# A two-layer graph attention kernel on eight cores: another order of work on ScalarE, GpSimd, VectorE and TensorE, and smaller last groups

**Profile.** One profiled execution on the slowest core, in us unless ns is written; L12 is line 12 of the kernel. 1 busy time (PEld: TensorE's weight loads), 2 busy tenths in 40 slices (PEclk: granted clock), 3 DMA queues, 4 the chain that ended last, 5 costly groups with the idle time before them and its releaser, 6 DMA issues.

```text
span 119.5 us, 2248 instructions; the slowest of 8 cores (114.4 to 119.5 us)
## 1 busy us (share of the span) xinstructions
PE 86.7 (73%) x729; PEld 72.7 (61%) x729; DVE 83.8 (70%) x409; ACT 52.9 (44%) x153; POOL 38.1 (32%) x63
## 2 busy tenths in 40 slices
PE   4936938989869777469568039999998999839400
PEld 4924636659648556248466037799977989639300
DVE  3485689859997649298421899999599976797500
ACT  4259968729697684531230002392074063063000
POOL 6088576201130277200058773332020210221000
PEclk9999595579999999986999965699999999995955
DMA  3998999899997029999999999999996400000030
GB/s 64 232 248 260 90 74 74 70 93 86 84 86 63 1 19 78 77 73 73 77 85 174 252 96 97 95 91 102 98 189 100 129 0 0 0 3 5 0 99 5
DMA packets 3857, 10.58 MB, mean 89 GB/s; under 512 B 530, under 2 KB 1298, under 8 KB 3712
## 3 DMA queue, kind: packets, MB, share of 16 engines
q0 software_dynamic: 2432, 7.70, 63.4%
q1 hardware_dynamic: 1408, 2.69, 8.5%
HBM read 27.79 MB, written 0.26 MB: 235 GB/s over the span
## 4 chain that ended last, share of the span: by engine, by line
PE 39%; DVE 27%; ACT 12%; issue 8%; POOL 5%; DMA 3%; DVEq 0%; ACTq 0%; POOLq 0%
PE acc L1287 14%; PE acc L1197 8%; PE acc L1270 5%; ACT arena L553 5%; PE acc L1305 4%; DVE stats L679 3%; DMA rows<-in_x 3%; DVE junk L715 3%; PE acc L1235 3%; PE acc L1186 3%; DVE fg L729 2%; ACT arena L606 2%; POOL rstd L406 2%; DVE meanvar L682 2%; PE acc L1172 1%
## 5 line engine op out<-in xcount | busy, mean ns | idle before, releaser
L1287 PE MATMUL acc<-gmat,arena 128*128 128x258 f16 x224 | 28.0, 285 | 0.0
L1287 PEld LDWEIGHTS acc<-gmat,arena 128*128 128x128 fp8e4 x224 | 22.5, 102 | 3.9
L1197 PE MATMUL acc<-gmat,arena 128*128 128x259 f16 x128 | 18.1, 302 | 3.5 <-issue 3.5
L1197 PEld LDWEIGHTS acc<-gmat,arena 128*128 128x128 fp8e4 x128 | 13.5, 107 | 7.1 <-issue 4.2
L610 ACT ACTIVATE arena<-acc 128x1024 uint16<-128x1024 uint16 x7 | 7.1, 1011 | 18.0 <-PE acc L1270 18.0
L1270 PE MATMUL acc<-ident_b,arena 128*128 128x128 bf16 x112 | 9.1, 243 | 8.1 <-DVE arena L861 7.7
L553 ACT ACTIVATE arena<-rows,nbias,rstd 128x128 f32<-128x128 f32 x32 | 13.6, 479 | 1.6 <-DVE nbias L693 1.6
L406 POOL TENSOR_TENSOR rstd<-veps,minus_half 128x4 f32<-128x4 f32 x8 | 8.2, 1027 | 18.1 <-DVE veps L684 18.0
L1270 PEld LDWEIGHTS acc<-ident_b,arena 128*128 128x128 bf16 x112 | 8.0, 112 | 9.0 <-DVE arena L861 8.1
L1186 PE MATMUL acc<-wl,arena 128*128 128x128 f32 x64 | 10.8, 319 | 3.7 <-ACT arena L527 3.0
L1186 PEld LDWEIGHTS acc<-wl,arena 128*128 128x128 f32 x64 | 9.1, 219 | 6.8 <-ACT arena L527 5.8
(11 more groups left out here) (165 smaller groups left out, 152.4 us busy)
## 6 DMA issues: line engine op xcount, KB each, us to landing
arena<-in_adj_own_t POOLq DMA_DIRECT2D x3, 512.0 KB, 16.9
rows<-in_x SPq DMA_DIRECT2D x1, 1024.0 KB, 9.7
rows<-in_x SPq DMA_DIRECT2D x2, 256.0 KB, 4.8
rows<-in_x SPq DMA_DIRECT2D x1, 512.0 KB, 7.4
arena<-in_adj_own_t POOLq DMA_DIRECT2D x2, 256.0 KB, 8.5
out<-outb SPq DMA_DIRECT2D x2, 128.0 KB, 1.9
wl<-in_w0ab SPq DMA_DIRECT2D x1, 193.0 KB, 3.9
wl<-in_w1all SPq DMA_DIRECT2D x1, 129.5 KB, 9.5
```

The costliest lines, as they stand in the source:

```text
L1197: mm = pe.matmul(acc[:, OWN_BANK + t, 0:2 * E1 + 1], mask_own[:, jb, t * P:(t + 1) * P], gmat0[:, jb, 0:2 * E1 + 1], start=(jb == 0), stop ...
L1287: mm = pe.matmul(acc[:, bank, 0:2 * E1], turned_f8[:, s, k, :, parity], gmat0[:, jb, 0:2 * E1], start=(jb == 0), stop=(jb == JB - 1))
```

**Starting point.**

- time, median of 3 runs: 121.11 us (120.9 to 122.14)
- profiled execution: 121.19 us; slowest core 2, span 119.5 us
- spans of cores 0 to 7: 117.1, 116.8, 119.5, 117.5, 117.3, 114.4, 118.0, 115.6 us
- granted clock of cores 0 to 7: 0.917, 0.931, 0.877, 0.904, 0.891, 0.953, 0.917, 0.917
- busy, core 2: PE 86.7, VectorE 83.8, ScalarE 52.9, GpSimd 38.1 us

**Task.**

```python
h = relu(layernorm(x))                       # x: 4096 x 128, adj: 4096 x 4096, about 2 neighbours a row
t = tanh(h @ W + b)                          # layer 0
e = (t @ a)[:, 0]
mask = (adj > 0) & (sum(t, axis=1) != 0)[None, :]
x = x + softmax_over(mask, e) @ (h @ W)
h = relu(layernorm(x))                       # layer 1
u = (h @ W1.T + b1) @ w + bw
v = (h @ W2.T) @ w
p = softmax(where(adj > 0, u[:, None] + v[None, :], NEG)) @ h
p = where(row has a neighbour, p, h)
x = x + 0.5 * p + 0.5 * h
```

**Change tried.**

- ScalarE: all four normalisations of unit b+2 come ahead of the high part of unit b (before: two ahead, two behind). The first slot copy comes ahead of the last high part.
- The three bias rows are copied by VectorE (before: by ScalarE, four times each; the matmul now reads one copy four times).
- TensorE: the first slot tile is transposed ahead of the own sums of units 6 and 7, and its first half is summed between them.
- GpSimd: the square root of the weight norms comes ahead of the second set of gathers; its consumers on VectorE (`centre`) come after the rows of group 0, and the look at the bounds comes after `weigh1(0)`.
- The groups of layer 1 are now slots (own), 2, 2, 1, 1, 1 (before: own, 2, 2, 2, 1). `keep_clock` has 14 transposes (before: 18).
- The accumulators of the second list and of the risk sum lie in another PSUM bank.

```diff
@@ -39,12 +39,13 @@
 OWN_AFTER = 2
 OUTSIDE = 4.0 * N
 
-GROUPS = (range(0, OT), range(OT, OT + 2), range(OT + 2, OT + 4), range(OT + 4, OT + 6), range(OT + 6, T1))
+GROUPS = (range(0, OT), range(OT, OT + 2), range(OT + 2, OT + 4), range(OT + 4, OT + 5), range(OT + 5, OT + 6),
+          range(OT + 6, T1))
 LAST = len(GROUPS) - 1
-LAYER1_AFTER = {2: (0,), 4: (1,), 5: (2,)}
+LAYER1_AFTER = {2: (0,), 4: (1,), 5: (2,), 6: (3,)}
 
 CLOCK_UP = 34
-CLOCK_LAST = 18
+CLOCK_LAST = 14
 
 E1 = D + 1
 GW = 2 * E1 + 2
@@ -159,7 +160,7 @@
         b0col = wl0[:, W_BCOL:W_BCOL + 1]
         wwcol = wl1[:, W_WW:W_WW + 1]
         bwcol = wl1[:, W_BW:W_BW + 1]
-        bias_parts = sb("bias_parts", [P, GT, D], BF16)
+        bias_parts = sb("bias_parts", [P, D], BF16)
         bhi = sb("bhi", [P, 2, D], BF16)
         brest = sb("brest", [P, 2, D], F32)
         wsq = sb("wsq", [P, D], F32)
@@ -231,15 +232,17 @@
         acc = ctx.enter_context(nc.psum_tensor("acc", [P, 8, GI], F32))
 
         pT = acc[:, 0, :]
-        LIST_BANK, PI_BANK, SLOT_BANK, OWN_BANK, RISK_BANK = 1, 2, 2, 4, 7
+        LIST_BANK, PI_BANK, SLOT_BANK, OWN_BANK, RISK_BANK = 1, 2, 2, 4, 3
+        LIST_B, RISK_AT = 264, 300
         pI = [acc[:, PI_BANK + n, :] for n in range(2)]
-        pFirst = [acc[:, n, 0:2] for n in (LIST_BANK, PI_BANK)]
-        pSteps = [acc[:, n, 8:8 + B_FB] for n in (LIST_BANK, PI_BANK)]
+        pFirst = [acc[:, n, c:c + 2] for n, c in ((LIST_BANK, 0), (PI_BANK + 1, LIST_B))]
+        pSteps = [acc[:, n, c + 8:c + 8 + B_FB] for n, c in ((LIST_BANK, 0), (PI_BANK + 1, LIST_B))]
         pListA = acc[:, LIST_BANK, 64:64 + A_TILES * (A_FB + 1)].rearrange("p (s j) -> p s j", j=A_FB + 1)
-        pListB = acc[:, PI_BANK, 128:128 + B_TILES * (B_FB + 1)].rearrange("p (s j) -> p s j", j=B_FB + 1)
+        pListB = acc[:, PI_BANK + 1, LIST_B + 64:LIST_B + 64 + B_TILES * (B_FB + 1)].rearrange("p (s j) -> p s j",
+                                                                                        j=B_FB + 1)
         pUV = acc[:, LIST_BANK, 255:255 + 2 * D + 1]
         pSq = acc[:, LIST_BANK, 256:256 + D]
-        pRisk = acc[:, RISK_BANK, 0:1]
+        pRisk = acc[:, RISK_BANK, RISK_AT:RISK_AT + 1]
         pTurn = [acc[:, n, :].bitcast(BF16) for n in range(2)]
         pTurnLong = acc[:, 0, :].bitcast(I32)
         pTurnWords = acc[:, 1, :].bitcast(U16)
@@ -258,8 +261,6 @@
         ones_ready = sem("ones_ready")
         lnscale_ready = sem("lnscale_ready")
         gones_ready = sem("gones_ready")
-        rest_ready = sem("rest_ready")
-        bias_zeroed = sem("bias_zeroed")
         bias_ready = sem("bias_ready")
         wsq_ready = sem("wsq_ready")
         wsq_summed = sem("wsq_summed")
@@ -493,13 +494,13 @@
             gather_slot(0)
             gather_slot(1)
             gather_slot(2)
+            pool.wait_ge(nrm_ready, 2)
+            pool.tensor_tensor(nrm[:, 2:4], nrm[:, 0:2], half[:], ALU.pow).then_inc(nrm_root, 1)
             pool.wait_ge(buffers_zeroed, 2)
             pool.wait_ge(idx_ready, 4)
             gather_rows(3)
             gather_slot(3)
             gather_rows(4)
-            pool.wait_ge(nrm_ready, 2)
-            pool.tensor_tensor(nrm[:, 2:4], nrm[:, 0:2], half[:], ALU.pow).then_inc(nrm_root, 1)
             gather_rows(5)
             gather_slot(4)
             for h in range(2):
@@ -544,45 +545,34 @@
                 act.wait_ge(fg_ready, b + 1)
                 act.activation(gmat0[:, GT * b:GT * b + GT, 0:E1], fg[:, b % 2, :, :], ACT.Copy).then_inc(hi_ready, 1)
 
-            def normalise(q, tiles):
+            def normalise(q):
                 act.wait_ge(nbias_ready, q + 1)
                 if q >= 2:
                     act.wait_ge(turned, q - 1)
-                for t in tiles:
+                for t in range(GT):
                     r = GT * q + t
                     act.activation(xh[:, q % 2, t, :], rows[:, r, :], ACT.Relu, bias=nbias[:, r:r + 1],
                                    scale=rstd[0][:, r:r + 1]).then_inc(xh_ready, 1)
 
-            def bias_row(n):
-                row = slice(32 * n, 32 * n + 1)
-                if n == 0:
-                    act.wait_ge(bias_zeroed, 1)
-                    act.wait_ge(w_landed, 16)
-                    part = b0row[row, :]
-                else:
-                    act.wait_ge(rest_ready, n)
-                    part = brest[row, n - 1, :]
-                act.activation(bias_parts[row, :, :], part.rearrange("p (o d) -> p o d", o=1).to_broadcast([1, GT, D]),
-                               ACT.Copy).then_inc(bias_ready, 1)
+            def copy_slots(s):
+                act.wait_ge(slots_turned, 2 * s + 2)
+                act.activation(turned_words[:, s, 1, :], pTurnWords, ACT.Copy, scale=8.0).then_inc(copied_act, 1)
 
             act.wait_ge(lnscale_ready, 1)
             act.activation(warm[:], lnscale[:], ACT.Exp)
-            bias_row(0)
-            normalise(0, range(GT))
-            bias_row(1)
-            bias_row(2)
+            normalise(0)
             copy_hT(0)
-            normalise(1, range(GT))
+            normalise(1)
             for b in range(UNITS):
                 make_tanh(b)
                 if b + 1 < UNITS:
                     copy_hT(b + 1)
                 make_exp(b)
                 if b + 2 < UNITS:
-                    normalise(b + 2, range(GT // 2))
+                    normalise(b + 2)
+                if b == UNITS - 1:
+                    copy_slots(0)
                 make_hi(b)
-                if b + 2 < UNITS:
-                    normalise(b + 2, range(GT // 2, GT))
 
             def make_exp1(group):
                 cols = columns_of(group)
@@ -605,11 +595,6 @@
                         mask, power = xmask[:, t - OT, D:XM], used_pow2[:, t - OT:t - OT + 1]
                     act.activation(scaled1[:, t, :], mask, ACT.Copy, scale=power).then_inc(scaled1_ready, 1)
 
-            def copy_slots(s):
-                act.wait_ge(slots_turned, 2 * s + 2)
-                act.activation(turned_words[:, s, 1, :], pTurnWords, ACT.Copy, scale=8.0).then_inc(copied_act, 1)
-
-            copy_slots(0)
             copy_slots(1)
             copy_slots(2)
             make_exp1(0)
@@ -630,10 +615,10 @@
             make_hi1(2)
             scale_masks(2, (1,))
             copy_slots(6)
-            make_exp1(3)
-            scale_masks(3, (0,))
-            make_hi1(3)
-            scale_masks(3, (1,))
+            for group in (3, 4):
+                make_exp1(group)
+                scale_masks(group, (0,))
+                make_hi1(group)
             make_exp1(LAST)
             scale_masks(LAST, (0,))
 
@@ -696,10 +681,15 @@
             def bias_rests():
                 dve.wait_ge(w_landed, 16)
                 link(dve.tensor_copy(bhi[:, 0, :], b0row))
-                dve.tensor_tensor(brest[:, 0, :], b0row, bhi[:, 0, :], ALU.subtract).then_inc(rest_ready, 1)
-                dve.wait_ge(rest_ready, 1)
+                link(dve.tensor_tensor(brest[:, 0, :], b0row, bhi[:, 0, :], ALU.subtract))
                 link(dve.tensor_copy(bhi[:, 1, :], brest[:, 0, :]))
-                dve.tensor_tensor(brest[:, 1, :], brest[:, 0, :], bhi[:, 1, :], ALU.subtract).then_inc(rest_ready, 1)
+                mark(dve.tensor_tensor(brest[:, 1, :], brest[:, 0, :], bhi[:, 1, :], ALU.subtract))
+
+            def bias_rows():
+                settle()
+                for n, part in enumerate((b0row, brest[:, 0, :], brest[:, 1, :])):
+                    row = slice(32 * n, 32 * n + 1)
+                    dve.tensor_copy(bias_parts[row, :], part[row, :]).then_inc(bias_ready, 1)
 
             def square_weights():
                 dve.tensor_tensor(wsq[:], w0_sb, w0_sb, ALU.mult).then_inc(wsq_ready, 1)
@@ -969,12 +959,13 @@
                                              in1=uprod[:, t, :], op0=ALU.mult, op1=ALU.add).then_inc(out_ready, 1)
 
             dve.memset(lnscale[:], float(np.log(W_SCALE))).then_inc(lnscale_ready, 1)
-            dve.memset(bias_parts[:], 0.0).then_inc(bias_zeroed, 1)
+            mark(dve.memset(bias_parts[:], 0.0))
             link(dve.memset(nrm[:], 0.0))
             dve.memset(slot_x[:, SKIPPED, :], 0.0).then_inc(buffers_zeroed, 1)
             x_stats(0)
             bias_rests()
             x_bias(0)
+            bias_rows()
             square_weights()
             x_stats(1)
             x_bias(1)
@@ -992,10 +983,8 @@
                     find_flags(1)
                 if b == 3:
                     find_flags(2)
-                if b == 6:
-                    find_flags(4)
-                if b == 7:
-                    find_flags(5)
+                if b >= 5:
+                    find_flags(b - 1)
                 weigh(b)
                 if b + 3 < UNITS:
                     x_bias(b + 3)
@@ -1012,24 +1001,22 @@
                 if b == 4:
                     reach_slots(0, A_FB)
                     list_slots(0, A_FB)
-            find_flags(6)
```

(77 more changed lines are left out.)

**Estimate beforehand.** TensorE's idle time and full transfer engines were taken to bound the middle almost equally. 1.0 + 2.2 - 0.8 + 0.7 gave about 3 us on core 2; the slowest core should fall about 2.2 us, to 118.9 us, range 116.4 to 121.4.

**Effect.** The kernel now needs 2.0% more time.

The changed kernel takes 123.65 us (median of 4 runs, 122.43 to 124.52) against 121.16 us for the kernel before beside it. The ratio is 1.020, with a 95% interval of 1.012 to 1.028: it is slower, where I had forecast 118.9 us and faster. The profiled execution took 123.36 us; its slowest core is core 6 with 121.6 us.

A forecast was written before the change was run, and what follows sets the result against it.

The forecast's parts named there:

- TensorE's idle 5.3 us ahead of the slot tiles: Mid-kernel, core 2: the new order removes most of TensorE's idle 5.3 us, worth about 1 us; the rest becomes gather waits.
- The gathers and turns would come 2 to 2.5 us earlier: Middle of the kernel: an earlier first list brings gathers and turns forward 2 to 2.5 us, counted as 2.2 us.
- The early part: Before the first list: ScalarE sheds 0.62 us bias rows and a 0.87 us wait; half counted, about 2 us gained.
- The tail: Last three tiles on VectorE: singles take 15.0 us against 11.0 plus a 1.7 us wait, a net 0.8 us loss.
- fewer transposes: Tail: four fewer clock transposes, at 0.2 us each, win 0.7 us.
- the overlap with earlier sums: Tail: sums ending earlier give back 1.5 us of the 2.3 us VectorE loses to single tiles.
- The strongest way to the other side: Slot tiles to end: gather waits lower TensorE's clock, sums lengthen, singles stack up, 122.6 us; slower overall given 0.13.

**Why the prediction was wrong.**

The change was forecast at 118.9 us and measured at 123.65 us, 2.0% slower than the kernel before (interval 1.2% to 2.8%).

**Main cause.** The second list of nodes, from which the second set of gathers gets its indices, is made later. TensorE takes its instructions in order, and in both kernels it turns the first slot tile, whose data a gather brings, ahead of the count and the list. In the kernel before, the own sums of unit 6 came ahead of that turn and filled the wait for the gather but for 0.26 us on one core. The changed kernel puts them behind the turn, and half of the first tile's sum with them. So TensorE stands idle until the gather lands, 4.31 us on the slowest core and 2.4 us on the mean, and then has more to do ahead of the list; on that core the own sums right behind the wait took 3.67 us instead of 1.94. From the first turn to the list it needed 7.8 us on the mean instead of 3.5, and the list began 1.9 us later. VectorE lost 1.1 us more, as it copies another slot tile ahead of its part of the list. The second set of gathers began at 61.5 us on the cores' mean instead of 58.5, and at 64.2 us on the slowest core (60.9 us on the slowest core before). Within the one execution, a core that began it later had the longer span, but for small inversions: 58.0 us went with 116.1, 59.2 with 117.3, 62.5 with 120.1, 64.2 with 121.6 us. With the same order, but the first slot tile turned from zeros that no gather brings (its sums are then left out), the kernel came from 1.020 (1.012 to 1.028) to 1.002 (0.993 to 1.011) of the kernel before: the wait is worth about 2.2 us in the changed kernel. The own sums put back ahead of the turn, and nothing else, were not tried, so how the delay divides between the wait and the work moved is read from the traces. That it also delays the group behind it is read from the trace too and was not tried alone: GpSimd issues the nine gathers in 11.5 us, and the root for the first group of layer 1 stood behind them until 75.7 us on the slowest core, 6.4 us after its input was there, with VectorE idle for 4.8 us of it.

**Second cause.** The last three tiles one by one. From the read of the fifth slot tile to the last low part VectorE took 13.8 us on every core, against 12.7 us on seven of the eight cores before (13.1 us on the eighth), of which 1.7 to 2.0 us was a wait for TensorE that has gone. With the old groups and the old 18 transposes that keep the clock up (14 in the changed kernel) put back, the changed kernel came from 1.020 to 1.009 (1.002 to 1.017), about 1.3 us; the intervals overlap, so the timelines and not this run carry the claim. The transposes were put back with the groups and not tried apart.

Step by step:

- *TensorE's idle 5.3 us ahead of the slot tiles would go, mostly into waits for gathers, and 1.0 us of it be won.* The waits for gathers ahead of the turns did grow, from 1.7 us a core on the mean to 6.9 us. But the forecast put the new order of TensorE at no cost: it counted neither the wait for the first gather with the own sums no longer in it, nor the work that now stood ahead of the second list. This is the step that failed. The trace of before had the number: on core 6 the first gather, issued at 39.9 us, let the turn begin only at 51.57 us, and the own sums ended at 51.3 us. Nothing earlier could be turned there, and what was taken out of that time had to come behind it.
- *The gathers and turns would come 2 to 2.5 us earlier, 2.2 us in the sum.* This is the term that the failed step spoiled. The first set came 0.9 us earlier (38.9 against 39.8 us), the second 3.0 us later. With ScalarE's new order, the bias rows on VectorE and the earlier root alone put into the kernel before, both came earlier, by 0.9 and 1.1 us.
- *The early part (ScalarE's normalising ahead of the high part, the bias rows on VectorE, the root ahead of the second gathers) is a gain.* Probably right in sign: alone on the kernel before it gave 120.75 us against 121.41 us, without an interval; the mean span fell by 2.4 us on the four cores that did not stall and by 0.8 us on the others.
- *The tail would lose about 0.8 us on VectorE and win 0.7 us by fewer transposes.* Together it lost about 1.3 us by the run and 1.0 us by the timelines. VectorE lost 1.1 us, as the three singles took 14.1 us and not 15.0; the overlap with earlier sums, set at 1.5 us, is not there when VectorE itself is late: it read the last sum 2.7 us after TensorE had ended it. The four transposes fewer (0.8 us at 0.2 us each, not 0.7) won next to nothing: from the last low part to the last division's first step it took 1.1 to 1.6 us in both kernels, 0.2 us less on the mean in the changed one.
- *The strongest way to the other side: waits for gathers between slot tiles, a lower clock, singles that stack up, 122.6 us.* Its pieces came: longer waits for gathers between slot tiles, slow sums behind them (5.4 us instead of 3.7 on core 6 at 77.4 us) and singles in a row. What it did not name came a step earlier: the wait ahead of the list, where it delays later gathers and not one tile.

A third suspect was the look at the bounds, moved into VectorE's full stretch. Put back ahead of the first group's score the kernel took 1.026 (1.018 to 1.034), no gain; its old place, an idle stretch of 4.6 us in the kernel before, was not tried.

The parts account for the loss roughly: the early part alone 0.995, the wait 1.8%, the tail 1.1%. With the wait and the single tiles both taken away the changed kernel was at 0.998 (0.991 to 1.004), a little short of the 0.991 that full adding would give; that difference isn't settled. A kernel with the second list ahead of the first slot tile began the second set of gathers at 57.3 us on the mean and yet took 125.5 us against 120.9 us, since four of its cores stalled for 5.5 to 8.8 us around 61 to 70 us; the other four had a mean span of 116.8 us, against 116.5 us before and 118.7 us in the changed kernel. So on cores without the stall the early list wins the loss back, and on the others it does not.

**What to carry to other kernels.**

Work moved ahead on an in-order engine brings its waits with it: before you count the idle time that it fills, ask which transfer it waits for, when that landed before, and whether anything behind it produces the indices or addresses of later transfers. What starts transfers is best put first on every engine that it passes, also ahead of copies that look short: one such copy cost 1.1 us here. Splitting the last group takes away a wait of the engine that processes it and adds a price for each group: here 1.7 us of wait went and 2.8 us of work came.

**What the runs showed of the hardware.**

One half of the cores can stall while the gathers run. In the kernel with the second list first VectorE stood 5.5, 8.7, 7.0 and 8.8 us on cores 0 to 3, with a releaser that the profile calls remote, and not so on cores 4 to 7. In the kernel with only the early part, on another chip, the stall was on cores 4 to 7: on core 4 TensorE let out one to three matmuls every 0.7 to 1.4 us from 64 to 71 us. There ScalarE began a copy at 71.34 us whose input TensorE had turned by 64.2 us, TensorE went on in full at 71.10 us, and VectorE worked through most of that time. A short form stands in the changed kernel too: on core 3 TensorE stood 1.20 and 1.26 us between single transposes at 74 to 76 us. The transfers of core 4 in that stretch, by queue (from 60 to 72 us: packets, MB, share of the 16 engines):

```profile
q0 software_dynamic: 593, 1.62, 99.6%
q8 instruction: 1, 0.02, 0.5%
q14 instruction: 1, 0.01, 0.2%
```

The gathers' queue fills the transfer engines and one packet of each instruction queue lies between them. That the engines ran out of instructions fits this, and is not shown: no run changed the supply of instructions, and core 0 of the same execution, which did not stall, has the same picture in that stretch (642 packets at 101.6%, and one packet on each of the two instruction queues). The Trainium skill ("Runtime: NRT & Kernel Launch", section "Instruction fetch mechanics") says that an engine's instruction memory is a FIFO refilled in blocks of 16 KiB by a DMA queue of its own. The packet of 0.02 MB agrees with that size. The page calls the cost of crossing such a block mostly hidden, which the stalls would contradict only if they are refills; no run here shows that they are. What the stalls wait for, and why one half of the cores has them, stays open.

The granted clock cost again behind the wait: on core 6 it was 0.50 from 51.1 to 54.6 us, the 1.2 GHz level, right behind the 4.31 us in which TensorE stood, and the turns took 1.86 us. At 1.00, the 2.4 GHz level, from 58.5 to 62.4 us, the same turns took 1.05 us.
